# First self-attention of a two-layer decoder: three masks move from the matrix engine to GpSimd selections behind the exponential, and the inverse root starts from Ln and Exp

### Which function is being tuned?

```python
BRANCH_CONFIGS = [(16, 0), (128, 16), (128, 0), (64, 144)]     # 4 branches x 16 heads, DH = 8
q = rope(rms_norm((X @ WQ + bQ).reshape(B, T, H_TOT, DH).transpose(0, 2, 1, 3)))
v = (X @ WV + bV).reshape(B, T, H_TOT, DH).transpose(0, 2, 1, 3)
k = rope((X @ WK + bK).reshape(B, T, N_SH, DH).transpose(0, 2, 1, 3))
k = jnp.tile(k, (1, N_BR, 1, 1))
w = jnp.einsum('bhqd,bhkd->bhqk', q, k) / jnp.sqrt(jnp.sum(k * k, axis=-1))[:, :, None, :]
dist = idx[:, None] - idx[None, :]
bmasks = jnp.stack([((dist >= g) & (dist < h)) for h, g in BRANCH_CONFIGS])
w = w * jnp.repeat(bmasks, N_SH, axis=0)[None]                 # a masked score is 0, not -inf
probs = jax.nn.softmax(jnp.concatenate([w, tanh(sinks)], axis=-1), axis=-1)
out = einsum(probs[..., :T], v) + probs[..., T:] * v_nulls
y = (out by branch @ WO + bO).mean over the branches
```

### What does the change do?

The three mask products of a round are gone from the matrix engine, and the scores start their banks themselves. Behind the exponential GpSimd overwrites the masked places of `P` with 1.0 by three selections (two for the near branch, one for the other two together), and the weighted sum waits for these. In the matrix engine's order the weighted sum of the round before goes from right behind the scores to the end of the round. With ones in the masked places the values' product holds the masked keys too; only the fourth branch needs a masked sum, and it gets its count from a fourth column of ones in `V`. ScalarE makes the guess of the inverse root by Ln and Exp with scale -0.5, after a preload of a table set that holds both, and VectorE does one Newton step, at the start of the next round instead of behind the guess. The product with the reciprocal writes its result with the branches innermost, so that the sum over branches reads neighbouring elements.

```diff
@@ self0_buffers / load_phase
-    n.NUMB, n.SINKV, n.SINKD = sb("NUMB", [128, 3, 64 * (D + 1)]), sb("SINKV", [128, 512]), sb("SINKD", [128, 64])
+    n.SINK = sb("SINK", [128, 64 * (D + 1)])
...
-            for br in range(3):
+            for br in range(BR):
                 at = 41 * br + D
                 pool.memset(n.V[:].rearrange("p t (h n) -> p (t h) n", n=HV)[:, :, at:at + 1], 1.0).then_inc(v_ones, 1)
...
@@ self_attention0, gpsimd
+            def keep(b, r):
+                p4 = P[:, r % 2].rearrange("p (g j q) -> p g j q", g=G, j=3)
+                pool.wait_ge(p_done, 4 * b + r + 1)
+                pool.affine_select(p4[:, :, 0], p4[:, :, 0], pattern=[[0, G], [1, T]], compare_op=ALU.is_ge, fill=1.0, base=0, channel_multiplier=-1).then_inc(p_near, 1)
+                pool.affine_select(p4[:, :, 1:3], p4[:, :, 1:3], pattern=[[0, G], [16, 2], [1, T]], compare_op=ALU.is_ge, fill=1.0, base=-16, channel_multiplier=-1).then_inc(p_kept, 1)
+                pool.wait_ge(p_near, 4 * b + r + 1)
+                pool.affine_select(p4[:, :, 0], p4[:, :, 0], pattern=[[0, G], [-1, T]], compare_op=ALU.is_ge, fill=1.0, base=15, channel_multiplier=1).then_inc(p_kept, 1)
...
             for b, r in ROUNDS:
+                if there(b):
+                    keep(b, r)
@@ scalar
+            def a_guess(b):
+                act.wait_ge(mean, b + 1)
+                act.activation(LN[:], SS[:], ACT.Ln).then_inc(log, 1)
+                act.wait_ge(log, b + 1)
+                act.activation(Y[:], LN[:], ACT.Exp, scale=-0.5).then_inc(guess, 1)
...
+            act.preload_act_table_set("natural_log_exp_and_others")
             for b, r in ROUNDS:
...
+                if r == 3 and there(b + 2):
+                    a_guess(b + 2)
@@ tensor
-                for br in range(BR):
-                    at = 41 * br
-                    last = pe.matmul(bank[5][:, br * 128:(br + 1) * 128], n.CF[:, CNM + br * 128:CNM + (br + 1) * 128],
-                                     values(b % 3)[:, :, at:at + D], start=True, stop=True)
+                last = pe.matmul(bank[5][:, 0:144], n.CF[:, CNM + 3 * 128:CNM + 4 * 128], values(b % 3)[:, :, 41 * 3:41 * 3 + D + 1], start=True, stop=True)
...
-                for g in range(G):
-                    pe.matmul(bank[g][:, 0:NQ], n.CB[:, BI:BI + 128], n.CB[:, BMASK:BMASK + NQ], start=True, stop=False)
                 for g in range(G):
                     rows = slice(32 * g, 32 * g + 32)
-                    last = pe.matmul(bank[g][:, 0:NQ], KZ[rows, b % 2, r], QT[rows, b % 2], start=False, stop=True)
+                    last = pe.matmul(bank[g][:, 0:NQ], KZ[rows, b % 2, r], QT[rows, b % 2], start=True, stop=True)
...
             def weighted(b, r):
-                pe.wait_ge(p_done, 4 * b + r + 1)
+                pe.wait_ge(p_kept, 2 * (4 * b + r + 1))
...
                 if there(b):
                     score(b, r)
-                done = 4 * b + r - 1
-                if there(done // 4):
-                    weighted(done // 4, done % 4)
...
                 if r == 3 and there(b - 1):
                     b_transpose(b - 1)
+                done = 4 * b + r - 1
+                if there(done // 4):
+                    weighted(done // 4, done % 4)
@@ vector
-            def a_guess(b):
+            def a_mean(b):
                 dve.wait_ge(ss, b + 1)
                 dve.tensor_scalar(SS[:, 0:48], SS[:, 0:48], 1.0 / D, RMS_EPS, ALU.mult, ALU.add).then_inc(mean, 1)
-                dve.tensor_scalar(SI[:], SS[:].bitcast(I32), 1, None, ALU.arith_shift_right).then_inc(guess, 1)
-                dve.tensor_scalar(Y[:].bitcast(I32), SI[:], -1.0, 1597463007.0, ALU.mult, ALU.add).then_inc(guess, 1)
-                for k in range(3):
-                    (three products of a Newton step)
+            def a_newton(b):
+                dve.wait_ge(guess, b + 1)
+                (three products of one Newton step)
...
             def b_base(b):
                 dve.wait_ge(ms_ps, b + 1)
-                dve.tensor_tensor(out, bank[5].rearrange("p (r h d) -> p h r d", r=BR, d=D),
-                                  SINKV[:].rearrange("p (h r d) -> p h r d", r=BR, d=D), ALU.add).then_inc(base, 1)
+                whole = lambda a: a.rearrange("p (h r k) -> p h r k", r=BR, k=D + 1)[:, :, 3]
+                dve.tensor_tensor(whole(NUMB[:, b % 3]), bank[5][:, 0:144].rearrange("p (h k) -> p h k", k=D + 1), whole(n.SINK[:]), ALU.add).then_inc(base, 1)
...
-                dve.tensor_copy(n3[:, :, D:D + 1], n.SINKD[:].unsqueeze(2)).then_inc(num, 1)
...
-                dve.tensor_reduce(CS[:].rearrange("p (h d) -> p h d", d=D), CX[:].rearrange("p (h r d) -> p h d r", r=BR, d=D), AX.X, ALU.add).then_inc(cs, 1)
+                dve.tensor_reduce(CS[:].rearrange("p (h d) -> p h d", d=D), CX[:].rearrange("p (h d r) -> p h d r", r=BR, d=D), AX.X, ALU.add).then_inc(cs, 1)
...
                 if r == 0 and there(b + 1):
-                    a_rope(b + 1)
+                    a_newton(b + 1), a_rope(b + 1)
...
                 if r == 3 and there(b + 2):
-                    a_ss(b + 2), a_v(b + 2), a_guess(b + 2)
+                    a_ss(b + 2), a_mean(b + 2), a_v(b + 2)
```

More of the change, by code:

```diff
@@ L129, in load_phase @@
         tanh_done, sink_done, made = sem("tanh_done"), sem("sink_done"), sem("made")
-        sinks, v_nulls, count, esink = sb("sinks", [128, 64]), sb("v_nulls", [128, 512]), sb("count", [128, 64]), sb("esink", [128, 64])
+        sinks, v_nulls, esink = sb("sinks", [128, 64]), sb("v_nulls", [128, 512]), sb("esink", [128, 64])
         half = sb("half", [128, NCB])
@@ L152, in _ @@
             pool.wait_ge(v_zero, 1)
-            for br in range(3):
+            for br in range(BR):
                 at = 41 * br + D
                 pool.memset(n.V[:].rearrange("p t (h n) -> p (t h) n", n=HV)[:, :, at:at + 1], 1.0).then_inc(v_ones, 1)
-            pool.wait_ge(v_ones, 3)
+            pool.wait_ge(v_ones, BR)
         @n.block.scalar
@@ L162, in _ @@
             act.dma_start(v_nulls[:], row(w["L0_attn_nulls_P"]).to_broadcast([128, 512])).then_inc(sinks_loaded, 16)
-            act.dma_start(count[:], w["const_count"]).then_inc(sinks_loaded, 16)
-            act.wait_ge(sinks_loaded, 48)
+            act.wait_ge(sinks_loaded, 32)
             act.activation(esink[:], sinks[:], ACT.Tanh).then_inc(tanh_done, 1)
@@ L175, in _ @@
             dve.wait_ge(sink_done, 1)
-            dve.tensor_tensor(n.SINKV[:].rearrange("p (h d) -> p h d", d=D), v_nulls[:].rearrange("p (h d) -> p h d", d=D),
-                              esink[:].unsqueeze(2).to_broadcast([128, 64, D]), ALU.mult).then_inc(made, 1)
-            for k in range(3):
[L179 to L182, removed]
+            sink = n.SINK[:].rearrange("p (h k) -> p h k", k=D + 1)
+            dve.tensor_tensor(sink[:, :, 0:D], v_nulls[:].rearrange("p (h d) -> p h d", d=D), esink[:].unsqueeze(2).to_broadcast([128, 64, D]), ALU.mult).then_inc(made, 1)
+            dve.tensor_copy(sink[:, :, D:D + 1], esink[:].unsqueeze(2)).then_inc(made, 1)
+            dve.wait_ge(made, 5)
 def nc_block(nc, ctx):
@@ L237, in self_attention0 @@
         sb, sem = buffers(nc, ctx, "a0_")
-        WQ, WK, WV, WO, bqk, bv, bo, NUMB, SINKV = n.WQ, n.WK, n.WV, n.WO, n.bqk, n.bv, n.bo, n.NUMB, n.SINKV
+        WQ, WK, WV, WO, bqk, bv, bo = n.WQ, n.WK, n.WV, n.WO, n.bqk, n.bv, n.bo
         loaded = n.self0_loaded
@@ L241, in self_attention0 @@
         QK, SQ, RA, RB, QR = (sb(k, [128, 512]) for k in ("QK", "SQ", "RA", "RB", "QR"))
-        SS, Y, A1, A2 = (sb(k, [128, 64]) for k in ("SS", "Y", "A1", "A2"))
-        SI = sb("SI", [128, 64], I32)
+        SS, LN, Y, A1, A2 = (sb(k, [128, 64]) for k in ("SS", "LN", "Y", "A1", "A2"))
+        NUMB = sb("NUMB", [128, 3, 64 * (D + 1)])
         QT, KZ, V = sb("QT", [128, 2, NQ]), sb("KZ", [128, 2, R, T]), n.V
@@ L252, in self_attention0 @@
         xT_ps, xT, qk_ps, qk, v_ps, v_rows, sq = (sem(k) for k in ("xT_ps", "xT", "qk_ps", "qk", "v_ps", "v_rows", "sq"))
-        ss, mean, guess, newton, scaled, qr, qkT_ps, qT, kz = (sem(k) for k in ("ss", "mean", "guess", "newton", "scaled", "qr", "qkT_ps", "qT", "kz"))
-        s_ps, p_done, pv_done, oT, oR_ps = (sem(k) for k in ("s_ps", "p_done", "pv_done", "oT", "oR_ps"))
+        ss, mean, log, guess, newton, scaled, qr, qkT_ps, qT, kz = (sem(k) for k in ("ss", "mean", "log", "guess", "newton", "scaled", "qr", "qkT_ps", "qT", "kz"))
+        s_ps, p_done, p_kept, pv_done, oT, oR_ps = (sem(k) for k in ("s_ps", "p_done", "p_kept", "pv_done", "oT", "oR_ps"))
+        p_near = sem("p_near")
         ms_ps, base, num, cs, cT_ps, cT, y_ps, x_new = (sem(k) for k in ("ms_ps", "base", "num", "cs", "cT_ps", "cT", "y_ps", "x_new"))
@@ L469, in a_ss @@
                 dve.tensor_reduce(SS[:], SQ[:].rearrange("p (h d) -> p h d", d=D), AX.X, ALU.add).then_inc(ss, 1)
-            def a_guess(b):
+            def a_mean(b):
                 dve.wait_ge(ss, b + 1)
```

(36 more changed lines are left out.)

### What does the profiler show before the change?

The page is one execution under the profiler, slowest core; times in us unless marked ns, Lnnn a source line. Parts: engine busy times, 40 slices in busy tenths (PEclk is TensorE's granted clock), DMA queues, the critical chain, the costliest instruction groups (busy, mean ns, idle before and its releaser), DMA issues. The chain is left out here.

```text
span 655.8 us, 10918 instructions
## 1 busy us (share of the span) xinstructions
PE 509.7 (78%) x4226; PEld 316.0 (48%) x4226; DVE 322.8 (49%) x757; ACT 224.3 (34%) x336; POOL 117.1 (18%) x105
## 2 busy tenths in 40 slices
PE   0499999977999999642815799856699735999995
PEld 0256555544564778531503466634466433444442
DVE  2768888725345665240215634421557244445553
ACT  1145545540466545134300124422255512222121
POOL 5200000001002222033453223232422110000000
PEclk9889999995899999955955869976589955999999
DMA  7900000000003900002011200002000050011101
GB/s 232 254 1 2 1 3 2 1 1 1 9 1 95 286 6 1 3 3 64 10 49 41 58 3 3 3 17 56 13 2 1 1 110 0 12 36 37 36 24 33
DMA packets 41547, 24.81 MB, mean 38 GB/s; under 512 B 15507, under 2 KB 38445, under 8 KB 41400
## 3 DMA queue, kind: packets, MB, share of 16 engines
q1 hardware_dynamic: 40156, 22.43, 13.5%
q0 software_dynamic: 768, 0.87, 0.5%
q10 hardware_dynamic: 576, 0.85, 0.4%
HBM read 19.48 MB, written 3.29 MB: 35 GB/s over the span
## 5 line engine op out<-in xcount | busy, mean ns | idle before, releaser
L315 ACT ACTIVATE a_P<-a_ps 128x1536 f32<-128x1536 f32 x32 | 46.5, 1452 | 53.3 <-PE a_ps L387 53.3
L1902 ACT ACTIVATE e_SG<-e_ps 128x512 f32<-128x512 f32 x34 | 20.3, 597 | 73.9 <-PE e_ps L1917 73.9
L1963 DVE TENSOR_TENSOR e_HU<-e_ps,e_SG 128x512 f32<-128x512 f32 x32 | 22.1, 692 | 42.0 <-PE e_ps L1928 42.0
L1928 PE MATMUL e_ps<-e_HW,W 128*128 128x512 f32 x64 | 32.6, 593 | 0.7 <-DVE e_HW L1966 0.7
L1917 PE MATMUL e_ps<-XTA,W 128*128 128x512 f32 x64 | 32.7, 592 | 0.0
L1916 PE MATMUL e_ps<-XTA,W 128*128 128x512 f32 x64 | 32.6, 592 | 0.0
L1244 ACT ACTIVATE a_PT<-a_ps 128x1024 f32<-128x1024 f32 x16 | 16.4, 1024 | 43.2 <-PE a_ps L1336 43.2
L387 PE MATMUL a_ps<-a_QT,a_KZ 32*128 32x384 f32 x256 | 30.4, 545 | 0.0
L384 PE MATMUL a_ps<-CB 128*128 128x384 bf16 x128 | 26.8, 333 | 3.5 <-ACT a_P L315 3.5
L655 ACT ACTIVATE x_PT<-x_ps 77x512 f32<-77x512 f32 x32 | 18.1, 591 | 30.8 <-PE x_ps L732 30.8
L642 POOL TENSOR_TENSOR x_P<-x_P,x_RD 128x1168 f32<-128x1168 f32 x8 | 17.4, 2170 | 61.2 <-DVE x_RD L846 61.2
(11 more groups left out here) (319 smaller groups left out, 1088.7 us busy)
## 6 DMA issues: line engine op xcount, KB each, us to landing
W<-in_L_ffn_W SPq DMA_DIRECT2D x48, 64.0 KB, 2.0
WGU<-in_L_ffn_w_gate SPq DMA_DIRECT2D x8, 256.0 KB, 4.5
WGU<-in_L_ffn_w_up SPq DMA_DIRECT2D x8, 256.0 KB, 4.6
WD<-in_L_ffn_w_down SPq DMA_DIRECT2D x8, 256.0 KB, 5.5
SELF<-in_const_sel SPq DMA_DIRECT2D x1, 768.0 KB, 5.5
slots_scratch<-w_ZERO SPq DMA_DIRECT2D x1, 645.0 KB, 5.7
l_ROWS<-slots_scratch SPq DMA_DIRECT2D x2, 258.0 KB, 3.1
ld_half<-in_const_half ACTq DMA_DIRECT2D x1, 512.0 KB, 3.9
```

Source lines behind the costliest of these rows:

```text
L315: act.activation(P[:, r % 2].rearrange("p (g n) -> p g n", g=G), scores, ACT.Exp).then_inc(p_done, 1)
L1902: act.activation(SG[:, q], bank[q], ACT.Silu).then_inc(silu, 1)
L1928: pe.matmul(bank[6 + q], w2, HU[:, q] if type(u) is int and u < 2 else HW[:, q], start=start, stop=stop).then_inc(y_ps, 1)
L1963: dve.tensor_tensor(HU[:, q], bank[2 + q], SG[:, q], ALU.mult).then_inc(hu, 1)
```

### How fast was the old version?

| what | before |
|---|---|
| time, median of 3 runs (us) | 654.5 (648.33 to 654.73) |
| the profiled execution's own time (us) | 657.56 |
| its span (us) | 655.8 |
| mean granted TensorE clock | 0.856 |
| PE busy (us, share) | 509.7 (78%) |
| DVE busy (us, share) | 322.8 (49%) |
| ACT busy (us, share) | 224.3 (34%) |
| POOL busy (us, share) | 117.1 (18%) |

### What happened to the run time?

Slower: a run takes 1.3% more time than it did.

The changed kernel takes 660.33 us (median of 4 runs, 656.11 to 665.17) against 654.0 us before; the ratio is 1.0132, with a 95% interval of 1.0082 to 1.0183. It is slower by 1.3% by this ratio (the two medians alone give 1.0%); the forecast was 637 us.

A forecast was written before the change was run, and what follows sets the result against it. The matrix engine bound the stage before; after, a loop of scores, exponential, selections and weighted sum would. Eight batches save 19 us, the tail adds 2.3, the start gives back about 1: 654.5 - 18 = 637 us, range 629 to 650.

The forecast's parts named there:

- What was removed: Matrix engine, per batch: mask products 3.0 us and three masked sums some 0.7 us gone, leaving about 10.3 us of work.
- the 88% that was forecast: Matrix engine after the change: expected some 88% busy, set against a clock that stayed 1.00 at 78% busy.
- the sum set 14.0 us for a batch: Closing sum over the stage's batches: 8 batches at (14.0 - 11.6) save 19 us.
- What was added: GpSimd between exponential and weighted sum: three selections over 2048 columns in all, about 2.3 us a round.
- 2.5 us less work a batch: VectorE: two of three Newton steps, the guess, a copy and most of the base sum go, about 2.5 us a batch.
- The binding loop: Scores, exponential, selections, weighted sum and hand-overs: about 5.7 us over two rounds, 2.85 a round, 11.4 a batch.
- The forecast's 11.6 us a batch: Batch length after the change: 11.4 us from the loop over two rounds, 11.6 with stalls.
- the way to a slower end: Matrix engine: GpSimd waits every round halve its clock, up to 20.6 us a batch, near 707 us; slower overall: chance 0.08.

### Why was the prediction wrong?

The main cause: the new selections read SBUF while VectorE multiplies pairs of SBUF tensors, each makes the other wait, and VectorE's stretched chain, not the matrix engine, then sets the length of a batch. With the selections replaced by fills of the same length that write SBUF but read nothing (which leaves the masks out), the rest of the change in place, the kernel took 637.58 us instead of 660.33. With the selections kept but moved to a buffer that nobody waits for, it took 662.53. So the overlap, with what follows from it, costs some 23 us of the time, and 28.1 us of the stage itself (its last write of X starts at 162.66 us in the kernel after, at 134.53 with the fills); 9.0 of these come through the clock, as told below. The selections' place in the chain costs 3 to 4 us at the stage's end, behind the steady batches: with no GpSimd work in the rounds the kernel took 633.76 us.

**What was removed.** The forecast took the mask products and three masked sums off the matrix engine, 14.0 to 10.3 us of work a batch. That was right: with the fills the engine was busy for 52.07 of 58.23 us (five batches, 10.4 us each) at clock 1.00, and its 89% busy is the 88% that was forecast. A small slip: the sum set 14.0 us for a batch that the trace before has at 14.21, worth 1.7 us over eight batches.

**What was added, the step that failed.** The selections were priced at 2.3 us a round from a selection in a later stage (1.09 us for 1024 columns), and VectorE was credited with 2.5 us less work a batch, both as if the two engines did not touch each other. Undisturbed that was right: the three selections take 0.63, 1.09 and 0.63 us, and with the fills VectorE was busy for 9.1 us a batch instead of 11.4. Together it was not: the selections average 0.72, 1.36 and 0.76 us, and VectorE was busy for 12.3 us a batch. Its product of 128x512 elements that writes `a_RA` went from 0.69 us to a median of 1.47. In one batch the scaling, the two rotary products, the two combinations and the product with the reciprocal grew by 0.34, 0.78, 0.42, 0.32, 0.89 and 0.19 us over a batch with fills, 2.9 us together, and that is the growth of VectorE's part of the batch, 8.3 to 11.2 us. Products with one operand in PSUM and reductions kept 0.68 and 0.69 us beside the same selections, and the fills, which only write, left the products at what they take with no GpSimd work. Another GpSimd instruction that reads SBUF, the addition of the output bias, stretched a product of 0.42 us to 1.92 in the run with fills. So it is GpSimd's reading of SBUF against VectorE's second SBUF operand. The Trainium skill, page "SBUF — State Buffer", section "Who interferes with whom", says that "A DVE instruction with two SBUF inputs contends with a GpSimd instruction that reads SBUF", not with one that only writes it, and that the shared port pair is "an exclusive lock". The trace agrees: 1.47 us beside selections, 0.69 beside fills, and the two take turns, each instruction ending its own length, less some 0.14 us, after the end of the other engine's.

**The binding loop was the wrong one.** The forecast saw a loop of scores, exponential, selections and weighted sum over two rounds, 5.7 us. With no GpSimd work at all the batch is 11.8 us, as with the fills (11.7), so that loop did not bind. What binds closes over a batch: VectorE from the write of X to the key mask (8.3 us), then on the matrix engine the value projection, which waits for the key mask, the transpose, a weighted sum, the scores and the output projection (3.4 us at clock 1.00), then the write of X again. The forecast's 11.6 us a batch and its 637 us were met by the kernel with fills for this other reason, which is luck. Because VectorE's part lies in that loop, each microsecond by which it stretches is a microsecond of the batch; 8.3 + 3.4 = 11.7 undisturbed, 11.3 + 3.4 = 14.7 with contention alone.

**The clock, named as the way to a slower end.** The forecast's own way to a slower kernel, 707 us, was that waits for GpSimd in every round halve the clock; it thought this unlikely at 88% busy. It happened in part, and as a consequence: the matrix engine waited for VectorE (2.05 us for the key mask), was busy for 76% of the steady stretch and had a granted clock of 0.89 there. In one batch its share of the loop grew from 3.4 to 4.95 us, at a granted clock of 0.65; in the next the clock stayed 1.00 behind a wait as long, and the batch took 14.68 us instead of 16.16. Short products without any use, put into two of its waits, held the clock at 1.00: a batch took 14.7 us instead of 15.7, the last X came 9.0 us earlier, and the ratio to before went from 1.0132 (1.0082 to 1.0183) to 0.996 (0.9903 to 1.0017). In time that is 650.69 us (the four runs behind this ratio; the median of all ten is 655.56) instead of 660.33. The Trainium skill, page "TensorE: Matmul & The Clock Gate", section "What's actually happening", says that "the default state is throttled, and activity releases the throttle"; the runs agree, since activity without any use held the clock. So the clock has about 1 of the 4 us by which a batch is longer than with fills, and 9.0 of the 28.1 us of the stage; the other 19.1 remain with the clock at 1.00.

What stays open is why the clock fell behind the wait for the key mask in some batches and not in others. Not tried was an arrangement that keeps the selections and the output but not the overlap (one operand of the rotary products in PSUM, or other times for the selections).

### What carries over to other kernels?

Before work goes to GpSimd, list what VectorE runs at the same time: products of two SBUF tensors and GpSimd's reads of SBUF lengthen each other (0.69 to 1.47 us here), while operands in PSUM, reductions, and a GpSimd that only wrote stayed clear here. So an engine that stands idle may still cost time on another. A duration may be taken over from another stage only if the neighbours are the same there. And when the bottleneck is taken away, follow the next loop over all engines through a whole batch: here it ran through VectorE, which was 80% busy before and had looked harmless. Where later stages vary by themselves, judge a change by the end of its own stage too.

### What did the runs show of the hardware?

The hold-up stands inside the durations, not in the idle times: in the kernel after, VectorE's product that writes `a_RA` "takes" up to 1.47 us and a selection over 1024 columns up to 1.80, with no idle row that names the other engine, so the view of the waits doesn't show it; only durations against an undisturbed run do.

The new layout of `a_CX`, with the branches innermost, cost the product about what it gave the sum: with no GpSimd work in the rounds the product takes a median of 1138 ns (1061 to 1148; 692 before), and the sum over branches fell from 1067 to 686 ns on average.
